# Inverse norms by Ln and Exp on ScalarE with a Newton step on GpSimd, and norms fetched a head ahead

## The diff under test

The maximum with 1e-24 now goes to a tile of its own; ACT computes exp(-0.5 ln(x)) from it, ahead of the Exp of the decays; POOL refines that by one Newton step in four small operations, where it took four powers of 16 columns each. The budget of each of these pieces is 300 ns where a power had 3000. The pieces that read the norms of head i+2 move to the end of the list of period i, and the products of that head are loaded once the solve of head i+1 has read its own.

```diff
-        N_POW = 4
+        N_ROOT = 4
+        PRODS_READ = 1 + N_ROOT + 2 + 2 + 2
...
+                if i + 2 < NKH:
+                    products((i + 2) * NCH)
+                    sp.wait_ge(solve_chain, 1 + (i + 1) * N_PARTS + PRODS_READ)
+                    load_prods(i + 2)
                 store_mix(i + 1)
                 if i + 2 < NKH:
-                    products((i + 2) * NCH)
-                    load_prods(i + 2)
                     load_betas(i + 2)
...
                 def norms():
                     pool.wait_ge(ld_prods, (kk + 1) * 16)
...
-                    pool.tensor_scalar(inv_norm[:, 0, :], diag, 1e-24, None, ALU.max)
-                    link(pool.tensor_scalar(inv_norm[:, 1, :], prods[:, :, 2 * T], 1e-24, None, ALU.max))
-                def norm_powers(n):
-                    after()
-                    w = 2 * T // N_POW
-                    iv = inv_norm[:, :, :].rearrange("p a t -> p (a t)")[:, n * w:(n + 1) * w]
-                    link(pool.tensor_tensor(iv, iv, half[:, 0:w], ALU.pow))
+                    pool.tensor_scalar(norm_sq[:, 0, :], diag, 1e-24, None, ALU.max).then_inc(norms_set, 1)
+                    pool.tensor_scalar(norm_sq[:, 1, :], prods[:, :, 2 * T], 1e-24, None, ALU.max).then_inc(norms_set, 1)
+                    done[0] += 1
+                def root(n):
+                    sq, tmp, inv = norm_sq[:, :, :], norm_tmp[:, :, :], inv_norm[:, :, :]
+                    if n == 0:
+                        pool.wait_ge(root_set, kk + 1)
+                        pool.tensor_tensor(tmp, inv, inv, ALU.mult).then_inc(solve_chain, 2)
+                        done[0] += 1
+                        return
                     after()
+                    if n == 1:
+                        link(pool.tensor_tensor(tmp, tmp, sq, ALU.mult))
+                    elif n == 2:
+                        link(pool.tensor_scalar(tmp, tmp, -0.5, 1.5, ALU.mult, ALU.add))
+                    else:
+                        link(pool.tensor_tensor(inv, inv, tmp, ALU.mult))
...
                 def scales():
...
+                    done[0] += 1
+                    pool.tensor_tensor(beta_k_scale, beta_out_scale, inv_k, ALU.mult).then_inc(solve_chain, 1)
+                    pool.wait_ge(solve_chain, done[0])
+                    pool.sem_inc(scales_set, 1)
...
-                        + [(lambda n=n: norm_powers(n), POW_NS) for n in range(N_POW)]
+                        + [(lambda n=n: root(n), 300) for n in range(N_ROOT)]
...
             differences(1)
+            parts_of[1][0][0]()
...
-                    parts = solve_parts(i + 1, i * N_PARTS + (1 + N_PARTS))
-                    if not (isinstance(i, int) and i == NKH - 2):
-                        parts += [(lambda: subtract_decays(i + 2), 3000), (lambda: mask_decays(i + 2), 1900)]
+                    parts = parts_of[i + 1][1:]
+                    if i < NKH - 2:
+                        parts += [(lambda: subtract_decays(i + 2), 3000), (lambda: mask_decays(i + 2), 1900),
+                                  parts_of[i + 2][0]]
...
+            def norm_root(kk):
+                act.wait_ge(norms_set, 2 * kk + 2)
+                if kk:
+                    act.wait_ge(scales_set, kk)
+                act.activation(inv_norm[:, :, :], norm_sq[:, :, :], ACT.Ln).then_inc(root_ln, 1)
+                act.wait_ge(root_ln, kk + 1)
+                act.activation(inv_norm[:, :, :], inv_norm[:, :, :], ACT.Exp, scale=-0.5).then_inc(root_set, 1)
...
                     if j == EXP_SLOT and not last:
+                        norm_root(i + 1)
                         decay_exp(i + 1)
...
             act.activation(b_rows, b_rows, ACT.Sigmoid).then_inc(betas_act, 1)
+            norm_root(0)
             decay_exp(0)
```

More of the change, by code:

```diff
@@ L68, in build_program @@
         inv_norm = sb("inv_norm", [P, 2, T])
+        norm_sq = sb("norm_sq", [P, 2, T])
+        norm_tmp = sb("norm_tmp", [P, 2, T])
         gk = sb("gk", [P, 2, NV, T])
@@ L138, in build_program @@
             "o_mm", "y_ready", "y_sq", "out_mm", "ms_ready", "rstd_ready", "acc_done"))
-        sum_mm, ld_mix_end, wo_split, taps_set = map(sem, ("sum_mm", "ld_mix_end", "wo_split", "taps_set"))
+        sum_mm, ld_mix_end, wo_split, taps_set, norms_set, root_ln, root_set = map(sem, (
+            "sum_mm", "ld_mix_end", "wo_split", "taps_set", "norms_set", "root_ln", "root_set"))
+        scales_set = sem("scales_set")
         ld_ffn, had_mm, had_ev, had_add, w2_ready, w_high, w_low, lora_high, lora_low, msk = map(sem, (
@@ L193, in build_program @@
         EXP_SLOT = 1
-        N_POW = 4
+        N_ROOT = 4
         BEFORE_CAUSE = -1000.0
         FIRST_SPLIT = 18
-        BEFORE_STEPS = 1 + N_POW + 2 + 2 + 2 + 2 + 2
+        PRODS_READ = 1 + N_ROOT + 2 + 2 + 2
+        BEFORE_STEPS = 1 + N_ROOT + 2 + 2 + 2 + 2 + 2
         N_PARTS = BEFORE_STEPS + 2 * STEPS + 1
@@ L404, in _ @@
             split(wab_hi, wab_lo, wab_in, wab_split, 1)
-            SLOT_NS, SPLIT_NS, POW_NS = 6200, 750, 3000
+            SLOT_NS, SPLIT_NS = 6200, 750
             def qk_rest(n):
@@ L488, in scales @@
                     after()
-                    link(pool.tensor_tensor(beta_k_scale, beta_out_scale, inv_k, ALU.mult))
+                    done[0] += 1
+                    pool.tensor_tensor(beta_k_scale, beta_out_scale, inv_k, ALU.mult).then_inc(solve_chain, 1)
+                    pool.wait_ge(solve_chain, done[0])
+                    pool.sem_inc(scales_set, 1)
                 def decay_q(h):
@@ L581, in _ @@
             qk_rest(1)
-            first_parts = solve_parts(0, 1)
-            for n, (piece, _) in enumerate(first_parts):
+            parts_of = [solve_parts(kk, 1 + kk * N_PARTS) for kk in range(NKH)]
+            for n, (piece, _) in enumerate(parts_of[0]):
                 if n == BEFORE_STEPS - 1:
```

## The computation

```python
def _l2norm(a):
    n = jnp.sqrt(jnp.sum(a * a, axis=-1, keepdims=True))
    return a / jnp.maximum(n, 1e-12)
...
q = _l2norm(q)
kk = _l2norm(kk)
beta = jax.nn.sigmoid(b_raw)
...
def step(state, inp):
    q_t, k_t, v_t, b_t, d_t = inp
    state = state * d_t[..., None, None]
    Sk = jnp.einsum('bhi,bhij->bhj', k_t, state)
    delta = (v_t - Sk) * b_t[..., None]
    state = state + jnp.einsum('bhi,bhj->bhij', k_t, delta)
    o = jnp.einsum('bhi,bhij->bhj', q_t, state)
    return (state, o)
```

## The kernel as it stood

| what | before |
|---|---|
| time, median of 3 runs (lowest to highest) | 2643.01 us (2641.95 to 2644.24) |
| the profiled execution's own time; its span | 2642.55 us; 2640.8 us |
| busy: PE, DVE, ACT, POOL | 2452.9 (93%), 2042.2 (77%), 1398.1 (53%), 1900.3 us (72%) |
| window 1002 to 1134 us (132 us, one period): PE, DVE, ACT, POOL busy | 129.23, 118.87, 79.35, 111.30 us |
| mean granted clock | 0.98 |
| DVE `acc` idle until POOL `rstd`, whole kernel | 32.5 us, 17 times, longest 4.1 us |
| POOL `rstd` idle until ACT `ms`, window 1000 to 1266 us (two periods) | 30.3 us, 10 times |
| POOL powers on `inv_norm` | 64, median 2905 ns |
| ACT table loads at the Exp of the decays | 1283 ns each |

### Its profile

How to read it: one execution, slowest core, us unless ns; L and a number is a source line. 1 busy time by engine, 2 the same in 40 slices (tenths; PEclk the granted TensorE clock), 3 DMA queues, 4 the chain that set the end, 5 groups by cost and what they waited for, 6 DMA issues and landing times.

```text
span 2640.8 us, 71463 instructions
## 1 busy us (share of the span) xinstructions
PE 2452.9 (93%) x29120; PEld 2048.7 (78%) x29120; DVE 2042.2 (77%) x3293; ACT 1398.1 (53%) x2774; POOL 1900.3 (72%) x1831
## 2 busy tenths in 40 slices
PE   5584999999999999999999999999999989899998
PEld 4463888888888888888888888888887778788887
DVE  2676898989898989898989898989898768642221
ACT  2763565656565656565656565656564535432232
POOL 2287979797979797979797979797979891432322
PEclk9787999999999999999999999999999999999999
DMA  3232020202020202020202020202020202000000
GB/s 111 72 91 64 14 71 14 71 14 71 14 71 14 71 14 71 14 71 14 71 14 71 14 71 14 71 14 71 10 71 8 62 17 75 1 9 16 8 16 16
DMA packets 244637, 110.12 MB, mean 42 GB/s; under 512 B 220080, under 2 KB 233136, under 8 KB 239792
## 3 DMA queue, kind: packets, MB, share of 16 engines
q1 hardware_dynamic: 176608, 88.31, 12.6%
q10 hardware_dynamic: 67584, 17.05, 2.8%
q0 software_dynamic: 144, 0.52, 0.1%
HBM read 65.74 MB, written 40.11 MB: 40 GB/s over the span
## 4 chain that ended last, share of the span: by engine, by line
DVE 38%; issue 22%; PE 17%; POOL 14%; ACT 8%; DMA 1%; SPq 0%; POOLq 0%; ACTq 0%; DVEq 0%
DVE conv L1280 13%; DVE acc L1311 10%; DVE conv_half L1280 10%; ACT y_halves L1092 4%; DVE qkT L1305 4%; POOL solve L233 4%; POOL step_tmp L231 3%; PE psB L684 3%; POOL mixbuf L663 3%; PE psA L684 3%; PE psW L806 2%; PE psS L684 2%; PE psO L796 2%; POOL rstd L577 1%; PE psW L880 1%
## 5 line engine op out<-in xcount | busy, mean ns | idle before, releaser
L1280 DVE SCALAR_TENSOR_TENSOR conv<-psA,taps_v,conv 128x496 f32<-128x496 f32 (+2 forms) x768 | 548.1, 714 | 24.3 <-ACT conv L1063 6.3
L233 POOL TENSOR_TENSOR solve<-solve,step_tmp 128x62 f32<-128x62 f32 (+17 forms) x496 | 460.2, 928 | 38.9
L1280 DVE SCALAR_TENSOR_TENSOR conv_half<-psS,taps_qk,conv_half 128x496 f32<-128x496 f32 (+2 forms) x648 | 463.2, 715 | 15.2
L231 POOL TENSOR_TENSOR step_tmp<-solve 128x62 f32<-128x62 f32 (+17 forms) x496 | 438.5, 884 | 29.4
L1077 ACT ACTIVATE qkT<-conv_half 128x512 f32<-128x512 f32 x216 | 136.4, 632 | 600.2 <-DVE conv_half L1280 600.2
L577 POOL TENSOR_TENSOR rstd<-ms,half 128x4 f32<-128x4 f32 x256 | 259.8, 1015 | 267.6 <-ACT ms L1098 267.4
L1311 DVE SCALAR_TENSOR_TENSOR acc<-psW,rstd,acc 128x256 f32<-128x256 f32 x1024 | 422.5, 473 | 36.9 <-POOL rstd L577 32.5
L806 PE MATMUL psW<-wo_hi,y_halves 128*128 128x256 f32 x2048 | 399.1, 293 | 23.7 <-DVE acc L1311 13.4
L1317 DVE TENSOR_TENSOR y_halves<-qkT,y_halves 128x512 fp32r<-128x512 f32 x256 | 270.9, 1058 | 168.4 <-ACT y_halves L1092 168.3
L806 PEld LDWEIGHTS psW<-wo_hi,y_halves 128*128 128x128 f32 x2048 | 314.5, 190 | 30.0 <-DVE acc L1311 16.6
L796 PE MATMUL psO<-mixbuf,vtok 128*128 128x128 f32 x2048 | 297.2, 288 | 40.1 <-DMA mixbuf<-mix_d 33.8
(11 more groups left out here) (258 smaller groups left out, 5596.3 us busy)
## 6 DMA issues: line engine op xcount, KB each, us to landing
prods_d<-rows ACTq DMA_DIRECT2D x128, 130.0 KB, 3.0
solve<-prods_d SPq DMA_DIRECT2D x16, 1040.0 KB, 7.2
mix_d<-solve SPq DMA_DIRECT2D x16, 1024.0 KB, 4.8
mixbuf<-mix_d SPq DMA_DIRECT2D x128, 112.0 KB, 3.3
wvz_in<-in_w_vz SPq DMA_DIRECT2D x16, 516.0 KB, 4.0
wqk_in<-in_w_qk SPq DMA_DIRECT2D x16, 260.0 KB, 2.7
solve<-in_x SPq DMA_DIRECT2D x8, 512.0 KB, 4.6
wo_in<-in_w_o SPq DMA_DIRECT2D x16, 256.0 KB, 5.2
```

Of the source, the lines that this page charges most:

```text
L231: return (lambda: eng.tensor_tensor(tmp, dec[:, vs, 0:r, r].unsqueeze(3).broadcast_to([P, heads, r, n]), mix[:, vs, r, r:T].unsqueeze(2).b ...
L233: lambda: eng.tensor_tensor(rows_, rows_, tmp, ALU.subtract))
L1280: return dve.scalar_tensor_tensor(d, s, w[:, TAPS - 1 - j:TAPS - j], d, ALU.mult, ALU.add)
```

## A guess before measuring

Middle heads were taken as tight on PE, DVE and POOL, with the lateness of each `rstd` deciding. Middle heads 78 us, start plus 9, period 0 minus 7, vanishing waits minus 12: plus 68, so 2711 us, range 2665 to 2745.

## Timing with the edit

New time over old: 1.0442, so slower.

The changed kernel takes 2759.16 us (2758.89 to 2760.74, 4 runs), where the kernel before takes 2642.48 us (2641.09 to 2644.24) in the same comparison: a ratio of 1.0442, with a 95% interval of 1.0424 to 1.0461. It is slower by 117 us.

A forecast was written before the change was run, and what follows sets the result against it.

The forecast's parts named there:

- A late `rstd` in slot 0 costs DVE, then PE, about 6 us per head: Middle heads: POOL's wait for ACT's root and pieces packed ahead delay the next `rstd`; DVE, then PE, lose about 6 us.
- Thirteen heads pay it: Middle heads: thirteen of them each lose 6 us to the late `rstd`, 78 us together.
- ACT's wait at the start, plus 9 us: Start of the kernel: ACT's decays now wait for the norms that POOL writes, about 9 us more.
- Period 0 is paced by POOL and gets shorter, minus 7 us: Period 0: head 1's solve on POOL paces it and becomes shorter, saving 7 us.
- Waits for `rstd` that vanish, minus 12 us: Later in the kernel: DVE's waits for `rstd` that disappear with POOL's relief, saving 12 us.
- The strongest way to the other side: Slot 2 already waits for ACT's tables, so `rstd` has slack; only POOL's relief counts, about 2620 us; faster given 0.10.

## Review

### Why the direction was right and the size was not

The main cause of the 117 us is the order of POOL's work in slot 0 of each period. (A period is the work on one head, in 16 slots, while POOL solves the next head; `rstd` is the scale that POOL makes for each slot and that DVE's sum into `acc` needs.) The pieces of the root are budgeted at 300 ns, so the list put the scaling of q and the decayed q ahead of the `rstd` that DVE waits for, and behind a wait for ACT that ends late in the next slot. With the budgets set back to 3000 ns alone the kernel took 2670.9 us, against 2759.2 us: 88 of the 117 us. The rest is ACT's longer slot 1 (Ln, Exp and one more table load, added alone to the kernel before: 2659.4 us against 2641.8, 17.6 us) and ACT's wait for head 0's norms ahead of period 0 (taken away alone: 7.4 us less). These make 113 us; some 4 us are not put down to anything. The earlier load of the next head's products and the new place of its norms were not taken back alone.

The step that failed is the size of the loss. Four terms of the sum came out wrong by 49 us together: the cost of a middle head, the heads that pay it, period 0, and the waits that were to vanish. Each term, as the prediction put it:

- *A late `rstd` in slot 0 costs DVE, then PE, about 6 us per head.* The mechanism was right, in the wait and in the packing; the size was too small. The `rstd` came 10.3 us after its input. In the kernel before, DVE's sum began 2.9 us after its `rstd` had ended (1035.13 against 1032.23), so some 7.4 us of the delay were left, and DVE stood 7.43 us. The prediction had DVE lose time only up to the start of the `rstd`, near 1041 (5.9 us), and not up to its end 1.01 us later; and it had one table load ahead of the root, where there are two of 1.28 us. The loss was 7.5 us per period (139.4 against 131.9), 6.4 of it from the order (139.4 against 133.0 with the old budgets) and 1.1 from ACT's part (133.0 against 131.9 with that alone). The sum had left out ACT's part. It had also left out that PE, after 5.67 us of idleness, ran on at half clock: the twelve matmuls of the output projection and the six after them took 5.28 us, where the same eighteen took 2.90 us before. How much of these 2.4 us lies on the path was not isolated.
- *Thirteen heads pay it.* All fifteen periods that hold a solve did: DVE's first wait was 7.4 us in each of periods 1 to 13, 9.55 us in period 0 and 9.83 us in period 14. Periods 1 to 12 gave 90 us, and period 13 gave 4.3 us. Period 14, which the sum left out, gave 7.7 us: 126.8 against 119.1.
- *ACT's wait at the start, plus 9 us.* The first store of `mix` came 8.7 us later, and taking the wait away was worth 7.4 us.
- *Period 0 is paced by POOL and gets shorter, minus 7 us.* It was not paced by POOL: in the kernel before, DVE waited for `rstd` only twice in it, 5.0 us in all. It got longer by some 6 us: of 15.1 us lost up to its end, about 9 were lost ahead of it. Its root too hangs on ACT's slot 1: DVE's first sum waited 9.55 us for its `rstd` at 260.85, where it had waited 4.06 us before. With the budgets set back and the wait at the start taken away, period 0 still ended 2.0 us later than before (365.98 against 363.99).
- *Waits for `rstd` that vanish, minus 12 us.* There was nothing to win in the middle: in periods 1 to 12 of the kernel before, DVE waited for no `rstd` at all. Outside period 0 its waits lay in periods 13 and 14, 27.6 us, and in the changed kernel 26.6 us stand there beside the new waits in slot 2. With the old budgets POOL is busy for 1730 us, and in the kernel before with ACT's part added for 1899 us; yet a middle period takes 133.0 us in both. What POOL was spared it spent waiting: 141.6 us for the root, and 303.8 us instead of 285.1 for `ms`, the input of `rstd`.

Against the predicted 68 us, the middle periods with 13 gave 16 more, period 14 gave 8, period 0 gave 13 and the vanishing waits 12: 49 us in all, and 68 and 49 are the 117.

The strongest way to the other side was that slot 2 has slack while ACT changes its tables, which would have left only POOL's relief, at 2620 us. There is slack, but not enough: with the old budgets the `rstd` came 11.5 us after the one that opens slot 0, where it had come 7.6 us after it before, and DVE stood only 0.97 us. A delay of 10 us is far more than it holds. Nor was there relief to collect: with the budgets set back and the wait at the start taken away the kernel took 2663.7 us, against 2643.1 before.

### What to carry to other kernels

In an in-order engine that serves two masters, a cheaper piece is not only less work: where a list is filled by budgets, it pulls later pieces forward, ahead of something that another engine waits for, and perhaps behind a wait. Before such a piece is shortened, it should be looked up what then stands in front of the next short, urgent operation, and what each piece in front of it waits for. Busy time taken from an engine is worth something only where another engine waits for it in the stretch that paces the kernel: here 161 us of it, with the order and the start mended, were worth nothing.

### What the runs showed of the hardware

- In the changed kernel Ln and Exp on ACT, one behind the other, took two table loads of 1.28 us (1083.52 and 1085.09), and Silu a third. The Trainium skill, in "ScalarE: Activation LUTs", section "Table sets: the hidden batching unit", states that one set holds both exp and ln, so that ln followed by exp takes one load. This trace does not agree: it has two, and the measurement decides for this program.
- POOL's long products held up DVE's subtractions and not its convolution. With no piece of the solve in slot 0, `y_halves` took 2.42 us instead of 0.69 and `wo_lo` 2.42 instead of 0.47, each begun within 0.35 us after the start of a product on POOL. The Trainium skill, in "SBUF — State Buffer", section "Who interferes with whom", says that a DVE instruction with two inputs in SBUF contends with a GpSimd instruction that reads SBUF, and that the order of issue decides which of two blocks the other. The trace agrees: both subtractions have two tensors in SBUF as inputs, and the three steps of the convolution, which read one from PSUM, kept their 2.21 us at 1066.94, begun within POOL's product.
- In the changed kernel PE lost its clock in a stop and got it back late: granted 0.50 (1.2 GHz) from 1096 us on, with PE idle since about 1094.4; back at full speed (2.4 GHz) near 1105, when PE had been at work again since 1100.1. Over two middle periods (1000 to 1264 us) the mean granted clock was 0.96, and 1.00 before.
